# Index scores of a sparse attention kernel computed two key pieces at a time, through the ring of score buffers

## The edit

The four pieces of a tile's index scores become two pairs, at steps 5 and 11 of a window. The two matmuls of a pair stand side by side: one has its 64 contraction rows in array rows 0 to 63, the other in rows 64 to 127, and each writes a bank of its own. The pair does not use `misc`; it takes a turn of its own in the ring of three score buffers, between the turns of two steps. One ScalarE instruction drains both halves (2 x 480 columns). Steps 2 and 8 of a window become free for window maxima, whose sixteen jobs of a chunk take the first free steps from step 15 on. Waits are counted in turns of the ring.

```diff
+PAIR_STEPS = (5, 11)
...
     for t in range(TILES):
-        for i, r in enumerate((2, 5, 8, 11)):
-            at[WINDOW_STEPS * t + r] = ("index", (t, i))
         for i, r in enumerate((6, 13)):
             at[WINDOW_STEPS * t + r] = ("mask", (t, i))
-    free = [s for s in range(WINDOW_STEPS - 1, 3 * WINDOW_STEPS) if s not in at]
+    free = [s for s in range(WINDOW_STEPS - 1, 3 * WINDOW_STEPS) if s not in at and s % WINDOW_STEPS not in PAIR_STEPS]
...
+def pair_at(chunk, s):
+    t, r = divmod(s, WINDOW_STEPS)
+    if r in PAIR_STEPS and TILES * chunk + t + INDEX_LEAD < TOKENS // P:
+        return t, PAIR_STEPS.index(r)
+    return None
+def turns_before(chunk, s):
+    pairs = [1 for c in range(chunk + 1) for r in range(STEPS if c < chunk else s) if pair_at(c, r)]
+    return 2 * (STEPS * chunk + s) + len(pairs)
+def pair_turn(chunk, t, i):
+    return turns_before(chunk, WINDOW_STEPS * t + PAIR_STEPS[i]) + 2
...
+        def turn_buf(turn):
+            return turn % SCORE_BUFS
...
@@ scalar @@
+            def drain_pair(n, t, i):
+                turn, p = pair_turn(n, t, i), t % 2
+                act.wait_ge(scored, turn + 1)
+                if i == 0:
+                    act.wait_ge(select.topk_done, TILES * n + t + INDEX_LEAD - 1)
+                buf = turn_buf(turn)
+                nc.scalar.activation(
+                    select.index_scores[p][:, :].rearrange("p (a c) -> p a c", a=2)[:, :, i * PIECE:(i + 1) * PIECE],
+                    scores[:, buf * 2 * CHUNK:(buf + 1) * 2 * CHUNK].rearrange("p (a c) -> p a c", a=2)[:, :, 0:PIECE],
+                    ACT.Relu).then_inc(exps_done, 1)
...
                         for h in range(2):
-                            act.wait_ge(scored, 2 * STEPS * n + 2 * s + h + 1)
+                            turn = turns_before(n, s) + h
+                            act.wait_ge(scored, turn + 1)
                             if h == 0:
                                 act.wait_ge(probs_used, STEPS * n + s + 1)
-                            buf = (2 * s + h) % SCORE_BUFS
+                            buf = turn_buf(turn)
...
-                            if kind == "index":
-                                t, i = arg
-                                select.drain_index(act, jobs_before(n) + pos, TILES * n + t + INDEX_LEAD, t % 2, i)
-                            elif kind == "mask":
+                            if kind == "mask":
                                 select.drain_mask(act, jobs_before(n) + pos, masks[1 - u], *arg)
+                        if pair_at(n, s):
+                            drain_pair(n, *pair_at(n, s))
...
@@ vector @@
-                        scored_by = jobs_before(n) + (0 if t == 0 else job_position(n, "index", (t - 1, 3)) + 1)
+                        if t > 0:
+                            scored_by = exps_done, SCORE_BUFS + pair_turn(n, t - 1, 1) + 1
+                        elif n > 0:
+                            scored_by = exps_done, SCORE_BUFS + pair_turn(n - 1, TILES - 1, 1) + 1
+                        else:
+                            scored_by = misc_drained, SELECT_JOBS
                         select.topk_op(dve, tile, p, r, scored_by)
...
@@ tensor @@
-            def score_bank(s, j):
-                bank = 2 * ((2 * s + j // 2) % SCORE_BUFS) + j % 2
+            def score_bank(turn, half):
+                bank = 2 * turn_buf(turn) + half
                 return scores[:, bank * CHUNK:(bank + 1) * CHUNK]
-            def exclude(u, s, kt):
+            def fill_pair(n, t, i):
+                tile, p, turn = TILES * n + t + INDEX_LEAD, t % 2, pair_turn(n, t, i)
+                if i == 0:
+                    pe.wait_ge(select.index_q_loaded[p], 32 * (tile // 2 + 1))
+                    pe.wait_ge(select.index_k_loaded, 32 * ((n + 1 + (t >= 2)) // (CHUNKS // BATCH) + 1))
+                pe.wait_ge(exps_done, turn + 1)
+                for half in range(2):
+                    rows = slice(half * INDEX_DIM, (half + 1) * INDEX_DIM)
+                    mm = nc.tensor.matmul(score_bank(turn, half)[:, 0:PIECE], select.index_q[p][rows, :],
+                                          select.index_k[rows, i * PIECE:(i + 1) * PIECE], start=True, stop=True)
+                mm.then_inc(scored, 1)
+            def exclude(u, n, s, kt):
                 q = s // KEY_TILES
                 for j in range(4):
                     for c in range(BLOCKS):
                         tile, i = divmod(key_block(4 * q + j, kt, c), BLOCKS)
                         at, to = slice(i * BLOCK, (i + 1) * BLOCK), slice(c * BLOCK, (c + 1) * BLOCK)
-                        mm = nc.tensor.matmul(score_bank(s, j)[to, :], exclude_diag[at, at], masks[u][at, tile, :],
+                        mm = nc.tensor.matmul(score_bank(turns_before(n, s) + j // 2, j % 2)[to, :], exclude_diag[at, at], masks[u][at, tile, :],
                                               start=False, stop=True)
                     if j % 2 == 1:
                         mm.then_inc(scored, 1)
...
                         for half in range(2):
-                            i = 2 * s + half
-                            used = i - SCORE_BUFS if i >= SCORE_BUFS else (2 * STEPS - 1 - (2 * STEPS - 1 - i) % SCORE_BUFS) - 2 * STEPS
-                            pe.wait_ge(exps_done, SCORE_BUFS + 2 * STEPS * n + used + 1)
+                            turn = turns_before(n, s) + half
+                            pe.wait_ge(exps_done, turn + 1)
...
+                        if pair_at(n, s):
+                            fill_pair(n, *pair_at(n, s))
                         if s > 0:
                             weigh_values(n, s - 1)
```

More of the change, by code:

```diff
@@ L101, in needed @@
         return n > 0
-    if kind in ("index", "mask"):
-        return TILES * n + arg[0] + {"index": INDEX_LEAD, "mask": MASK_LEAD}[kind] < TOKENS // P
+    if kind == "mask":
+        return TILES * n + arg[0] + MASK_LEAD < TOKENS // P
     return n + 1 < CHUNKS
@@ L226, in drain_mask, with topk_op @@
                        self.misc[:, :].bitcast(mybir.dt.bfloat16)[:, 0:(hi - lo) * P].rearrange("p (a s) -> p a s", s=P)).then_inc(self.misc_drained, 1)
-    def topk_op(self, dve, tile, p, r, before=None):
+    def topk_op(self, dve, tile, p, r, scored_by=None):
         if r < 2 * (TOPK // 8):
             if r == 0:
-                dve.wait_ge(self.misc_drained, before)
+                dve.wait_ge(*scored_by)
             else:
@@ L630, in beside @@
                         dve.wait_ge(select.misc_filled, pro_job("mask", g - 1, 1) + 1)
-                    select.topk_op(dve, g, g % 2, r, pro_job("index", g, 3) + 1)
+                    select.topk_op(dve, g, g % 2, r, (select.misc_drained, pro_job("index", g, 3) + 1))
             def block_of(k, m, u):
@@ L880, in _ @@
                         if tile < TOKENS // P:
-                            if t == 0:
-                                sp.wait_ge(misc_filled, jobs_before(n))
+                            if t > 0:
+                                sp.wait_ge(scored, pair_turn(n, t - 1, 1) + 1)
+                            elif n > 0:
+                                sp.wait_ge(scored, pair_turn(n - 1, TILES - 1, 1) + 1)
                             else:
-                                sp.wait_ge(misc_filled, jobs_before(n) + job_position(n, "index", (t - 1, 3)) + 1)
+                                sp.wait_ge(misc_filled, SELECT_JOBS)
                             select.load_index_q(sp, tile, tile % 2)
@@ L920, in _ @@
                 n = b * (CHUNKS // BATCH) - 2
-                pool.wait_ge(misc_filled, jobs_before(n) + job_position(n, "index", (1, 3)) + 1)
+                pool.wait_ge(scored, pair_turn(n, 1, 1) + 1)
                 select.load_index_k(pool, b)
@@ L1125, in weigh_values @@
                 q, kt = divmod(s, KEY_TILES)
-                pe.wait_ge(exps_done, SCORE_BUFS + 2 * STEPS * n + 2 * s + 2)
+                pe.wait_ge(exps_done, SCORE_BUFS + turns_before(n, s) + 2)
                 if kt == 0:
@@ L1151, in _ @@
                             pe.wait_ge(keys_loaded[q], 16 * QUAD_LOADS * (n // (CHUNKS // BATCH) + 1))
-                        pe.wait_ge(exps_done, SCORE_BUFS + 2 * STEPS * n)
+                        pe.wait_ge(exps_done, SCORE_BUFS + turns_before(n, 0))
                         with pe.Fori(0, HEADS) as h:
@@ L1183, in _ @@
                                         at = key_block(head, kt, c) * BLOCK
-                                        mm = nc.tensor.matmul(score_bank(s, 2 * half + j)[c * BLOCK:(c + 1) * BLOCK, :],
+                                        mm = nc.tensor.matmul(score_bank(turn, j)[c * BLOCK:(c + 1) * BLOCK, :],
                                                               keys[0:ROWS, head, at:at + BLOCK], queries[u][0:ROWS, head, :],
@@ L1188, in _ @@
                                     at = key_block(head, kt, 0) * BLOCK
```

(4 more changed lines are left out.)

## The program it belongs to

```python
def attention(x):                       # xn = layernorm(x), x is (4, 2048, 256), float32
    q, k, v = proj(wq, bq), proj(wk, bk), proj(wv, bv)      # 16 heads of 16
    A = 2048 - 128
    q_idx = x @ wqi.T + bqi                                 # 64 wide
    k_idx = x[:, :A] @ wki.T + bki
    idx_scores = relu(einsum('bse,bae->bsa', q_idx, k_idx)) # 2048 x 1920 for each of 4
    _, top_idx = top_k(idx_scores, 64)
    k_g, v_g = gather(k[:, :, :A], top_idx), gather(v[:, :, :A], top_idx)
    scores = concat(q . k_g, where(window_mask, -inf, q . k[:, :, A:])) * 0.25
    return softmax(scores) @ concat(v_g, v[:, :, A:]) @ wo.T + bo
def ffn(x): ...                         # a small feed-forward sum
out = x + attention(layernorm(x)) + ffn(layernorm(x))
```

## The kernel as it stood

| what | value |
| --- | --- |
| time of the profiled execution | 3439.98 us |
| span of the profile | 3437.8 us |
| TensorE matmul busy | 3261.3 us, 95% |
| VectorE busy | 2706.2 us, 79% |
| ScalarE busy | 2458.8 us, 72% |
| mean granted TensorE clock | 0.981 |
| VectorE MAX8 over 1920 scores, mean of one | 2.157 us, x512 |
| VectorE MATCH_REPLACE8, mean of one | 2.143 us, x512 |
| ScalarE drain of one index piece, mean of one | 0.576 us, x256 |
| TensorE step with a window job (score matmuls start at 1512.92, the next at 1515.57) | 2.65 us |

### Its profile

The page is one execution under the profiler, slowest core; times in us unless marked ns, Lnnn a source line. Parts: engine busy times, 40 slices in busy tenths (PEclk is TensorE's granted clock), DMA queues, the critical chain, the costliest instruction groups (busy, mean ns, idle before and its releaser), DMA issues.

```text
span 3437.8 us, 74124 instructions
## 1 busy us (share of the span) xinstructions
PE 3261.3 (95%) x32826; PEld 1064.5 (31%) x32826; DVE 2706.2 (79%) x2541; ACT 2458.8 (72%) x2851; POOL 344.3 (10%) x491
## 2 busy tenths in 40 slices
PE   7788859999999999999999999999999999999998
PEld 4344432232323223232323232323222232323222
DVE  4399876989898988888888979888988888888500
ACT  4455536777777777777787777777777777777876
POOL 3333361000000220000001210000002200000000
PEclk9899979999999999999999999999999999999999
DMA  4544364010202350202003430202024502010000
GB/s 121 134 128 122 121 135 67 10 28 3 34 13 34 53 77 9 28 9 28 15 20 47 58 52 10 28 3 34 14 27 59 78 9 28 9 21 15 8 14 7
DMA packets 158245, 147.11 MB, mean 43 GB/s; under 512 B 53331, under 2 KB 147542, under 8 KB 157910
## 3 DMA queue, kind: packets, MB, share of 16 engines
q1 hardware_dynamic: 139766, 104.24, 14.1%
q0 software_dynamic: 16256, 37.64, 8.0%
q10 hardware_dynamic: 1888, 0.28, 0.0%
HBM read 86.26 MB, written 55.05 MB: 41 GB/s over the span
## 4 chain that ended last, share of the span: by engine, by line
PE 65%; ACT 10%; DVE 7%; issue 3%; DMA 0%; SPq 0%; DVEq 0%
PE outs L1130 22%; PE scores L1189 22%; PE scores L1091 8%; ACT probs L952 7%; PE misc L200 7%; ACT masks L225 3%; PE misc L1075 2%; PE misc L1119 2%; DVE index_scores L241 2%; DVE top L239 2%; DVE maxima L971 2%; DVE left_out L245 1%; PE misc L1105 1%; PE misc L1111 1%; DMA queries<-shift_parts 0%
## 5 line engine op out<-in xcount | busy, mean ns | idle before, releaser
L952 ACT ACTIVATE probs<-scores 128x1024 f32<-128x1024 f32 x2048 | 1981.6, 1022 | 697.2 <-PE scores L1091 669.1
L239 DVE MAX8 top<-index_scores 128x8 f32<-128x1920 f32 x512 | 1104.4, 2157 | 11.1 <-issue 0.9
L1130 PE MATMUL outs<-probs,v_sb 128*17 128x512 f32 x8192 | 1082.7, 599 | 21.1 <-ACT probs L952 12.5
L241 DVE MATCH_REPLACE8 index_scores<-top,index_scores 128x1920 f32<-128x1920 f32 x512 | 1097.0, 2143 | 0.0
L1189 PE MATMUL scores<-queries,keys 99*128 99x512 bf16 x3840 | 1001.0, 382 | 23.5 <-DMA queries<-shift_parts 21.5
L1189 PEld LDWEIGHTS scores<-queries,keys 99*128 99x128 bf16 x3840 | 297.1, 98 | 1061.1 <-ACT probs L952 541.9
L1091 PE MATMUL scores<-masks,exclude_diag 32*32 32x512 bf16 x15360 | 418.5, 385 | 1.6 <-issue 1.5
L200 PE MATMUL misc<-index_k,index_q 64*128 64x480 f32 x512 | 274.9, 617 | 22.4 <-DMA index_q<-index_qk 19.8
L971 DVE TENSOR_REDUCE maxima<-misc 128x4 f32<-128x512 f32 x256 | 174.6, 682 | 116.8 <-PE misc L1075 116.8
L1091 PEld LDWEIGHTS scores<-masks,exclude_diag 32*32 32x32 bf16 x15360 | 132.1, 87 | 410.3 <-issue 410.1
L1130 PEld LDWEIGHTS outs<-probs,v_sb 128*17 128x17 f32 x8192 | 136.9, 95 | 341.5 <-issue 223.9
(11 more groups left out here) (106 smaller groups left out, 1683.1 us busy)
## 6 DMA issues: line engine op xcount, KB each, us to landing
queries<-q_parts SPq DMA_DIRECT2D x96, 256.0 KB, 9.9
keys<-k_parts POOLq DMA_DIRECT2D x96, 256.0 KB, 10.6
q_parts<-parts SPq DMA_DIRECT2D x32, 384.0 KB, 2.7
k_parts<-parts SPq DMA_DIRECT2D x32, 384.0 KB, 2.7
x_in<-in_L_attn_x_dram SPq DMA_DIRECT2D x18, 512.0 KB, 3.8
values<-v_out SPq DMA_DIRECT2D x16, 544.0 KB, 5.3
residual<-res SPq DMA_DIRECT2D x16, 512.0 KB, 2.9
y<-residual SPq DMA_DIRECT2D x16, 512.0 KB, 4.0
```

Of the source, the lines that this page charges most:

```text
L239: self.nc.vector.max(self.top8[:, :], self.index_scores[p][:, :]).then_inc(self.topk_step, 1)
L241: self.nc.vector.match_replace(self.index_scores[p][:, :], self.top8[:, :], self.index_scores[p][:, :], -1.0)\
L952: nc.scalar.activation(probs[s % 2][:, 2 * h:2 * h + 2], scores[:, buf * 2 * CHUNK:(buf + 1) * 2 * CHUNK] .rearrange("p (a s) -> p a s", a ...
L1130: mm = nc.tensor.matmul(outs[32 * j:32 * j + V_COLS, :], v_sb[:, q, j, kt * V_COLS:(kt + 1) * V_COLS], probs[s % 2][:, j], start=kt == 0, ...
```

## On the chip

The edit saved 3.3% of the run time.

The changed kernel takes 3331.83 us, the median of four runs (3326.26 to 3332.31), against 3443.28 us before, now the median of four runs (3441.49 to 3450.3). The medians differ by 111.5 us; the measured ratio is 0.9669, with a 95% interval of 0.9652 to 0.9686. The span of the profiled execution is 3330.0 us, 107.8 us shorter than before, at the same mean granted clock of 0.981.

What follows compares the result with a forecast made beforehand. The prediction took TensorE, 95% busy, to bound the kernel where the change acts. From 3442.9 us it took off 110 for the pairs and added 15 for VectorE, giving 3348 us, range 3322 to 3395.

Steps and rivals of the forecast that it cites:

- The main cause: Phase two on TensorE: 116 pairs of index pieces cost about 1.05 us each in place of 2.00, 110 us less.
- the open point: TensorE's index pairs: whether both halves really run at once, as matmuls on disjoint cells do in the trace; no separate size.
- The opposite outcome: TensorE's index pairs: float32 passes don't overlap, a pair takes 2.0 us, the time is about 3453 us; chance of slower 0.05.
- The ring of score buffers: Index step: the ring should hold, the next scores needing the second buffer only about half a microsecond after starting at 1518.89.
- ScalarE isn't hurt: ScalarE's drain of index scores: one drain of 960 columns replaces two of 480; no time charged.
- VectorE giving back 15 us: Freed steps taking window maxima: VectorE needs more than TensorE's 2.65 us, so TensorE waits 1 us a chunk, 15 in all.

## Afterwards

### Why the prediction was right, and which step of it missed

The kernel was forecast at 3348 us, 3322 to 3395, and took 3331.83. The main cause of the gain was the one forecast. One term, which gave part of the gain back, turned out to be nothing.

**The main cause: two matmuls in different row halves of TensorE's array run at the same time.** Before, the index scores of a tile came as four matmuls over 64 rows each, one at a time. The forecast had one of these pieces delay TensorE's next work by 1.00 us, and a pair of them, side by side in the array, by 1.05 us in place of 2.00. Measured, a pair delays it by 1.00 us: the four passes of a pair take 1.08 us, the two of a single piece took 1.07. There are 116 pairs in place of 232 pieces, so 116 us go, where 110 were forecast; a regular chunk with its eight pairs fell from 182.67 us to 174.69. With both matmuls of a pair put in the same 64 array rows (which leaves the index scores of half the keys out) and nothing else changed, the pair took 1.80 us, the chunk 181.06 us and the kernel 3433.99 us in place of 3331.83. With the second matmul of each pair left out (which leaves out the same scores), the kernel took 3330.50 us, so the second one costs nothing that can be measured. The Trainium skill, in the page TensorE: Matmul & The Clock Gate, section Part 3: Packing small matmuls — row/col tiling, puts the span of matmuls in different tiles of the array at the duration of one and some 4 ns for each further one; 1.08 us against 1.07 agrees with it.

**What the inference rested on.** In the trace before, no two float32 matmuls ran side by side in different row groups. It had bf16 ones doing so, sixteen in 0.43 us over four row groups and four banks, and float32 ones in different column groups, eight passes in 1.05 us. That the two carry over to float32 in row halves, with 128 columns of weights for each half, was the open point, and it held fully. The opposite outcome was priced with 2.0 us for a pair that does not overlap; with both matmuls in the same rows it measured 1.80. So of the 1.00 us that a pair saves, 0.80 is overlap and 0.20 is saved merely by issuing two matmuls of a kind back to back, as one job and not two.

**The ring of score buffers.** The pair takes a turn in the three score buffers of the ring, and the forecast was that TensorE would not be held up by it, as the exponentials free the next buffer before the following step wants it. It held: in most of phase two (520 to 3300 us) TensorE's score matmuls waited for ScalarE 2 times, 1.4 us in all and nearly all of it in the first chunk, against 0.2 us before. In the pair step shown the drain of the pair ends at 1464.53 us, and the score matmuls that write its buffer again start at 1466.47 us. With single pieces sent through the ring the kernel took 3443.74 us, a ratio of 0.9998 to the kernel before, so the gain does not come from leaving the shared bank `misc` either.

**ScalarE.** One drain of 960 columns takes 978 ns, two of 480 took 2 x 576 = 1152 ns. The forecast that ScalarE isn't hurt held. It sat idle for 697 us ahead of its exponentials before and for 597 us after, so this saving lies off the path.

**The step that missed: VectorE giving back 15 us.** The steps freed from index pieces take window maxima, twelve in a window in place of ten. The forecast said that such a step needs 2.83 us of VectorE, 0.68 for the maximum and 2.15 for the top-k, while TensorE's step takes 2.65, and that TensorE would wait 1 us a chunk for it. This term was sized at 15 us and measured 0. Between 520 and 3300 us (most of phase two) TensorE waited for maxima 29 times before, 8.6 us, and 29 times after, 8.7 us; with the maxima at their old steps the kernel took 3336.72 us, no less.

The traces show what the forecast had wrong. It added two durations, but VectorE starts the top-k instruction 0.59 us after the maximum, and from one maximum to the next it takes 2.69 us in the mean and not 2.83. So in a run of such steps VectorE falls behind TensorE by 0.04 us a step and not by 0.18. It catches up where no maximum is due: its idle time until TensorE had scores for the maxima was 105.6 us before and 60.6 us after, 31.0 and 32.2 of it in one wait at the start of the stretch. TensorE's 29 waits all come behind the one additional VectorE instruction of a tile (`left_out`, 1.16 us), which both kernels have. Over the whole execution VectorE is idle 731.6 us before and 628.9 us after: the shorter chunks were paid out of that, and VectorE stayed off the path at 81% busy.

**What stays open.** By steps 116 us should go, by spans 107.8 went, by medians 111.5. In the two profiled executions the steps of phase two took 106.5 us less. Apart from the waits that recur in every chunk, nine steps before and fourteen after are more than 0.3 us longer than the median of their kind, by 10.5 us in all before and 20.2 us after. These 9.7 us more are what is missing of the 116. One of these steps is a wait of 1.2 us for ScalarE in the first chunk. The larger part, 6.4 us, is time in which TensorE waited for nothing that the profile shows: 3.7 us before, 10.1 us after, one gap of 3.2 us among them. Each such gap above 0.3 us comes while the DMA engines are wholly busy, before the change too, and the kernel with pairs and the maxima at their old steps has a gap of 2.4 us at the same step of the same chunk as the one of 3.2 us. What holds TensorE up there is not shown. The other kernels with pairs have 6.8 to 11.0 us of such gaps and the one with single pieces through the ring 4.0, but each figure is of one execution, and why there is more of it with pairs was not tried. The forecast of 3348 us less the 15 us that were not given back, less 6 us for a pair costing 1.00 and not 1.05, plus these 6.4 us, makes 3333 us, against 3332 measured; that it comes so close is in part chance, as runs of one kernel lie up to 11 us apart.

### What to carry to other kernels

Where a matmul contracts over 64 rows or fewer and TensorE is what the time hangs on, look for a second one of the same length that can stand in the other rows and write another bank; here it was free in float32, with 64 rows a matmul and equal lengths. What a pair costs is read from the start of the work behind it, not from the durations. The Trainium skill's page TensorEngine Tiling (Array Packing), section Gotcha 1: PSUM Pressure, asks that different row tiles write different banks; the kernel here does so, and no run tried one bank for both. It found the two banks in a turn of a ring that already existed, and that turn cost nothing: its drain finished 1.9 us before the buffer was wanted again. Before charging a second engine's burst of work to the main engine, read how far apart that engine's instructions start and not how long each lasts (2.69 us against 2.83 here), and look up how long it waited for the main engine in the same stretch, for the burst is paid from there first.

### What was not expected of the hardware

Two float32 matmuls of 64 x 480 back to back in the same array rows delay the next work by 1.80 us, not by twice the 1.00 us of one. The second adds 0.80 us, two passes of 0.40, so that about 0.20 us of a single one comes once for the job. What these 0.20 us are is not shown. They made up 0.20 of the 1.00 us that a pair saved.

The float32 passes of two matmuls in different row halves pair up on their own. The program issues two matmuls, the trace shows four passes, and two of them start within the first 0.02 us, against one in the first 0.39 us when both matmuls stand in the same rows. The second pass of the first half does not hold up the first pass of the second half.

On VectorE, the profile's durations of a maximum and a top-k instruction behind it overlap by some 0.09 us, and a sequence of them is shorter than the sum of its durations.
